# Four graph layers on one core: the edge constants' parts made ahead of the second graph's adjacency, and their transfers behind its scores

**Profile.** The page is one execution under the profiler, slowest core; times in us unless marked ns, Lnnn a source line. Parts: engine busy times, 40 slices in busy tenths (PEclk is TensorE's granted clock), DMA queues, the critical chain, the costliest instruction groups (busy, mean ns, idle before and its releaser), DMA issues.

```text
span 690.7 us, 19876 instructions
## 1 busy us (share of the span) xinstructions
PE 624.5 (90%) x7191; PEld 497.1 (72%) x7220; DVE 579.2 (84%) x1705; ACT 545.7 (79%) x1271; POOL 364.7 (53%) x435
## 2 busy tenths in 40 slices
PE   4856999989899898989899898989999999989865
PEld 2733868769596877869596777859587877869554
DVE  5786898997979899898989899898989889897731
ACT  3775769978797988979798888979798978976443
POOL 3154583637746556565646646574655655527421
PEclk9978999999999999999999999999999999999996
DMA  8943681460908245180806436180813645200001
GB/s 109 202 135 107 80 141 62 90 110 7 210 3 149 69 107 108 49 168 3 186 33 125 91 97 120 29 187 4 158 59 101 101 106 96 79 2 17 16 1 32
DMA packets 171629, 61.24 MB, mean 89 GB/s; under 512 B 136642, under 2 KB 155147, under 8 KB 171531
## 3 DMA queue, kind: packets, MB, share of 16 engines
q1 hardware_dynamic: 170898, 59.73, 42.0%
q10 hardware_dynamic: 632, 0.22, 0.3%
HBM read 55.60 MB, written 4.33 MB: 87 GB/s over the span
## 4 chain that ended last, share of the span: by engine, by line
PE 49%; DVE 30%; issue 13%; ACT 3%; POOL 2%; DMA 1%; SPq 1%; DVEq 1%; POOLq 0%; ACTq 0%
PE ps L1756 11%; PE ps L1957 7%; PE ps L1742 6%; DVE st L1144 5%; PE ps L1941 4%; DVE adj_tr L1170 3%; PE ps L1855 3%; PE ps L1892 2%; PE ps L1912 2%; DVE best L1350 2%; DVE mv L1148 2%; DVE part L1277 2%; PE ps L1852 2%; PE ps L1805 2%; PE ps L1792 2%
## 5 line engine op out<-in xcount | busy, mean ns | idle before, releaser
L812 ACT ACTIVATE side<-d_all,sd 128x512 bf16<-128x512 f32 x256 | 163.6, 711 | 39.6 <-DVE pos L1288 33.3
L497 POOL TENSOR_TENSOR rstd<-ve,half_neg 128x4 f32<-128x4 f32 (+1 forms) x67 | 83.9, 1252 | 199.8 <-DVE ve L1369 78.9
L1756 PE MATMUL ps<-part,pos 128*128 128x66 bf16 x3072 | 104.0, 194 | 1.0 <-DVE pos L1288 0.7
L1756 PEld LDWEIGHTS ps<-part,pos 128*128 128x128 bf16 x3072 | 100.4, 98 | 4.0 <-DVE pos L1288 1.1
L1288 DVE TENSOR_TENSOR pos<-side,none 128x2048 bf16<-128x2048 bf16 x64 | 85.7, 1339 | 8.7 <-ACT side L812 5.5
L1350 DVE TENSOR_REDUCE best<-ps 128x128 f32<-128x896 f32 x64 | 69.1, 1082 | 14.1 <-PE ps L1856 14.1
L1742 PE MATMUL ps<-part,nmask 128*128 128x66 bf16 x1536 | 54.7, 197 | 20.9 <-DVE part L1277 18.0
L1742 PEld LDWEIGHTS ps<-part,nmask 128*128 128x128 bf16 x1536 | 51.6, 99 | 27.7 <-issue 27.6
L1957 PE MATMUL ps<-u,adj_tr 128*128 128x128 f32 x512 | 61.6, 280 | 0.7 <-ACT u L912 0.7
L1957 PEld LDWEIGHTS ps<-u,adj_tr 128*128 128x128 f32 x512 | 60.1, 197 | 1.4 <-ACT u L912 1.4
L556 POOL TENSOR_TENSOR val<-hv,val 128x512 f32<-128x512 f32 x32 | 42.4, 1344 | 33.4 <-ACT val L778 33.4
(11 more groups left out here) (164 smaller groups left out, 1471.6 us busy)
## 6 DMA issues: line engine op xcount, KB each, us to landing
adj_blk<-in_adj SPq DMA_DIRECT2D x64, 256.0 KB, 7.1
d_all<-d_dram SPq DMA_DIRECT2D x64, 256.0 KB, 5.0
adj_in<-in_adj SPq DMA_DIRECT2D x16, 1024.0 KB, 7.2
x_in<-in_x SPq DMA_DIRECT2D x16, 256.0 KB, 2.9
out_y<-y_out SPq DMA_DIRECT2D x15, 256.0 KB, 6.1
d_dram<-sd_t SPq DMA_DIRECT2D x64, 2.0 KB, 1.4
w_sb<-in_L_gnn_W SPq DMA_DIRECT2D x7, 64.0 KB, 2.3
b_sb<-in_L_gnn_b SPq DMA_DIRECT2D x1, 256.0 KB, 3.5
```

The source lines that it names most:

```text
L497: G.tensor_tensor(rstd[:, cut], ve[:, cut], half_neg[:, cut], ALU.pow).then_inc(power, 1)
L812: last = A.activation(side[:, t, :], d_all[:, h, :], ACT.Sign, bias=sd[:, 0, h, t:t + 1])
L1756: last = mm(ps[:, B_HEADS[q] + i // 2, o:o + VAL], pos[h % 2][:, t, i * P:(i + 1) * P], parts[n][:, t, h, :], start=False, stop=(i % 2 == ...
```

**Timings so far.**

| | before |
|---|---|
| median of 3 executions | 693.5 us (692.88 to 695.97) |
| profiled execution | 692.51 us |
| its span | 690.7 us |
| granted TensorE clock, mean share of full speed | 0.979 |
| PE busy | 624.5 us (90%) |
| DVE busy | 579.2 us (84%) |
| ACT busy | 545.7 us (79%) |
| POOL busy | 364.7 us (53%) |
| chain that ended last | PE 49%, DVE 30%, issue 13% |

**Task.**

```python
# layer 2, per graph: A_list = [A, A, shift, A^T, A^T, shift^T, I], 7 relations
HW  = einsum('bnf,rfo->rbno', h, W[:, :F]) + einsum('rd,rdo->ro', W_edges, W[:, F:])[:, None, None, :]
AHW = einsum('rbnm,rbmo->rbno', A, HW)
out = max(AHW, axis=0) + b
```

**Patch.** On VectorE `edge_parts` stands ahead of the second graph's `adjacency` and of `bias_rows`; it stood behind both. On SyncE's queue the scores of heads 1 to 3 of the second graph are issued ahead of `load_edge_rows`; they stood behind it. No operation is added or taken away.

```diff
@@ -444,8 +444,8 @@
             load_features(at(3))
             load_weights()
             scores_in((0,))(at(1))
+            scores_in((1, 2, 3))(at(1))
             load_edge_rows()
-            scores_in((1, 2, 3))(at(1))
             load_adjacency(at(2))
             load_blocks(at(2))
             load_features(at(4))
@@ -1482,9 +1482,9 @@
             norm1(at(0))
             degrees(at(0))
             top_score(at(1))
+            edge_parts()
             adjacency(at(1))
             bias_rows()
-            edge_parts()
             weights(at(1))
             no_edges(at(1))
             head(0)(at(1))
```

**Effect.** New time over old: 0.989, so faster.

| | before | after |
|---|---|---|
| median of 4 executions | 693.19 us (692.41 to 695.97) | 686.65 us (682.80 to 686.79) |
| ratio of the times, estimated from all executions | | 0.989, 95% interval 0.986 to 0.9921 |
| profiled execution | 692.51 us | 686.79 us |
| its span | 690.7 us | 685.0 us |
| mean granted TensorE clock | 0.979 | 0.985 |

The kernel is faster by 6.5 us between the medians, by 5.5 to 9.7 us by the interval (693.19 times 1 less 0.9921 and 0.986). The prediction had the direction and named 4.6 us.

The account below looks back on a forecast made before the run. The prediction took the kernel to be bound, where the change acts, by the edge constants' transfers that the first relation waits for. One term, 4.6 us, was taken from 693.5, giving 688.9 us, range 685.8 to 692.8.

Parts of the forecast that it names:

- The wait: At the first relation: constants land about 5.24 us earlier, at 56.8; it then waits for the copy and starts 4.7 us earlier.
- The clock, the step that failed: At VectorE's first maximum: its idle 4.58 us go, giving a gain of 4.6 us; no clock term was named.
- VectorE's work: Before the second graph's weights: the work stays the same in sum, so its previous operation still ends at 61.58.
- The carrying to the end: From the first relation on: every engine runs a fixed order, so most of the 4.6 us should reach the end.
- The scores' place in the queue: Scores of heads one to three no longer behind the constants: ScalarE's next signs come earlier and should not hold this back.
- The rival of stretched edge parts: Edge parts beside GpSimd's work: all four stretch by about 1.2 us, VectorE nearly 5 us late, 698 us; slower 0.08.

**Why the prediction was right in kind and too small.**

The main cause of the measured gain is that the first relation of the first graph no longer waits for the edge constants, and that TensorE, which no longer stands idle for 5.35 us there, keeps its full clock. When the transfers and the wait were taken out of the kernel before and nothing else was changed, it took 687.88 us, against 693.47 before; the whole change took 686.65. In both kernels the second graph's scores, which follow the constants in the queue, come earlier as well, and the gain needs that too (below).

- **The wait.** The prediction said that the constants hold up the relation, that they land some 5 us earlier, and that the copy of the last product is then the next bound, so that the relation starts 4.7 us earlier. The mechanism held: after the change the relation waits for that copy. The size was 3.8 us: 62.12 less 59.18 is 2.94, and the profiled execution after was 0.89 us late ahead of any moved work. What was missing is 0.53 us in a product ahead of the copy, which ran longer (5.63 and not 5.10 us, at a granted clock of 0.60 and not 0.84 from 50 to 54 us), and 0.35 us between the copy's end and the relation's start, which the prediction put at nothing.
- **The clock, the step that failed.** The prediction priced VectorE's idle 4.58 us as the whole gain, as if the relation behind it kept its duration. It did not: from the relation's start to the first maximum the kernel before has 4.04 us, the one after 2.11; from the first maximum to the second 2.98 and 1.87. That makes 3.0 us that the sum left out; the granted clock there was 0.50 and then 0.71 in two windows of 4 us before, and 1.00 after. Wait and clock together are 3.83 and 3.04, or 6.87 us: the 5.98 us by which VectorE's next comparison came earlier, plus the 0.89 late. Five matmuls of no use in the wait, with nothing moved, brought the first of these durations to 2.14 us while the relation started no earlier, which shows that the clock and not the data made it slow.
- **VectorE's work.** The prediction let VectorE's work ahead of the first maximum keep its length, so that no more than its idle 4.58 us could be gained there. It took 15.86 us and not 17.24, mostly because the small subtraction took 0.29 us and not 1.42 and one comparison 1.23 and not 1.98, so VectorE was ready when TensorE was. With VectorE's old order and without the transfers and the wait, VectorE itself set the first maximum (61.51, with no idle time before it).
- **The carrying to the end.** The prediction expected most of the lead to reach the end. In the profiled execution 1.6 us were given back, at a pause of TensorE of 2.22 us that is as long before as after; the clock fell there in the profiled execution after and not in the one before. With the move on VectorE alone the profiled execution had no such fall and kept its 5.8 us through. So the order of work carries the lead whole where the clock does not fall at that pause.
- **The scores' place in the queue.** The prediction held that they should not hold the change back. They did not, but because the constants left the queue earlier: with the move on VectorE alone the scores behind them came 4.3 us earlier as well, and the kernel took 687.04 us, the same as with both, so the second move adds nothing that can be measured to it. That the scores come earlier is needed all the same. ScalarE took 10.21 us from the second head's signs to the third head's comparison wherever that comparison waited for it, so with the signs where they were, by this estimate only 1.4 of the 6.0 us could have been kept. No run has early constants and late scores. The second move by itself gave 1.7 us (691.79), which is not explained.
- **The rival of stretched edge parts** priced the kernel at 698 us. The four operations took 0.60, 1.13, 0.62 and 1.08 us beside GpSimd's work, where before they took 0.61, 1.08, 0.62 and 1.08; the small subtraction that had taken 1.42 us fell to 0.29. The Trainium skill, page "SBUF — State Buffer", section "Who interferes with whom", says that a VectorE operation with two inputs in SBUF contends with a GpSimd operation that reads SBUF. The 1.42 us beside a GpSimd addition of 1.27 us agree with it; the 1.13 us beside a GpSimd power of 2.29 us, started together, show no block. Nor is the 1.42 us fixed: with the transfers and the wait taken out, the same subtraction and addition again started together, and then the subtraction took 0.29 us, the addition 1.42 and VectorE's next operation 1.26.

**What to carry to other kernels.**

A wait on TensorE's path costs its length and then the time in which the matmuls behind it run at the half clock: compare the duration of the same matmuls in an undisturbed round with that behind the wait, and look at the granted clock of the window, before the wait alone is written into a sum. Small transfers that sit once in a long queue of issues, as eleven did here, are best started as early as their data allow, and what stands behind them in the queue is freed with them. Ask too which other engine the transfers behind them feed: to keep TensorE busy in the wait restored the clock here but not the time of the kernel, since the scores for ScalarE were late as well.

**What the runs showed of the hardware that was not expected.**

A pause of TensorE of 2.22 us, the same in every trace, lowered the granted clock in three of the seven profiled executions and not in the other four (48 matmuls in 2.88 us after the change, in 1.66 us before it). It cost 1.5 to 1.7 us each time. Each kernel was profiled once, so whether the kernel or the single execution decides it is not shown; the 19 times of the kernel before that stand beside four of the runs spread from 691.31 to 695.17 us, with a mean granted clock of 0.982 in the fastest and 0.973 in the slowest. A float32 matmul of 128x512 counts as two instructions in the profile, about 0.44 us each at the full clock (22 in 9.61 us).
